# Prologue order: condition rows ahead of LoRA-A, both mixing halves behind the second convolution, their splits ahead of that sample's own

### What is the reference?

```python
def _L0_cond_ref(x, c, weight, c_weight, bias):
    out = lax.conv_general_dilated(x, weight, window_strides=(1,), padding=[(4, 4)],
            dimension_numbers=('NCH', 'OIH', 'NCH'), feature_group_count=4)     # 9 taps
    ctx = jnp.einsum('nd,od->no', c, c_weight)
    return out + ctx[:, :, None] + bias[None, :, None]

def _L0_ffn_ref(x, gate, kernel, bias, lora_A, lora_B, lora_A_shared, lora_B_shared):
    base_out = jnp.matmul(x, kernel) + bias
    A_eff = jnp.einsum('bn,nri->bri', gate, lora_A)      # "mixing": 16 LoRAs, rank 32, 2048 inputs
    B_eff = jnp.einsum('bn,nor->bor', gate, lora_B)
    Ax = jnp.einsum('bri,bti->btr', A_eff, x_flat)
    ...
```

### What was edited?

SyncE waits for the store of the condition rows and loads the first two pairs of them to `crow_bc` ahead of the shared LoRA-A and of LoRA-A. On TensorE `mix_a(1)` comes right behind `mix_a(0)`, both ahead of the third convolution. ScalarE and VectorE split all 16 pieces behind the second convolution, ahead of the splits of that sample's output (`c_high(1)`, `c_low(1)`), and SyncE stores all four quarters at sample 1. The split of the shared LoRA-A moves from ahead of the first sample's output to behind its splits.

```diff
--- before.py
+++ after.py
@@ -173,6 +173,11 @@
 
         @block.sync
         def _(sp):
+            def load_crow(k):
+                sp.dma_start(crow_bc[k % 2][:, :, :],
+                             scr["crow"][2 * k:2 * (k + 1), :].unsqueeze(0).to_broadcast([P, 2, C])
+                             ).then_inc(crow_in[k % 2], 16)
+
             sp.wait_ge(zeroed, 1)
             for q in range(PH):
                 sp.dma_start(T[q * GC:(q + 1) * GC, :, q:q + TAPS, :], a["taps"]).then_inc(taps_in, 16)
@@ -188,6 +193,9 @@
             load_x(sp, a, xb, x_in, 1)
             sp.wait_ge(crow_ok, 1)
             sp.dma_start(scr["crow"], crow[:, :]).then_inc(crow_st, 16)
+            sp.wait_ge(crow_st, 16)
+            load_crow(0)
+            load_crow(1)
             sp.dma_start(ash[:, :, :], a["laS"].rearrange("(m q) r -> m q r", q=KC)).then_inc(ash_in, 16)
             for j in range(NJ):
                 sp.dma_start(loraA[:, j, :, :], a["loraA"][j * P:(j + 1) * P, :]
@@ -195,13 +203,6 @@
             sp.dma_start(keysT[:, :], a["keysT"]).then_inc(rk_in, 16)
             sp.dma_start(wrT[:, :], a["wrT"]).then_inc(rk_in, 16)
             sp.dma_start(wr[:, :], a["wr"]).then_inc(rk_in, 16)
-            sp.wait_ge(crow_st, 16)
-
-            def load_crow(k):
-                sp.dma_start(crow_bc[k % 2][:, :, :],
-                             scr["crow"][2 * k:2 * (k + 1), :].unsqueeze(0).to_broadcast([P, 2, C])
-                             ).then_inc(crow_in[k % 2], 16)
-
             def store_la(t):
                 sp.wait_ge(fa_lo, LQ * (t + 1))
                 sp.dma_start(la[:, LQ * t:LQ * (t + 1), 0:2 * R].bitcast(F32),
@@ -214,8 +215,6 @@
                 sp.dma_start(scr["ca"][p, S2:S4 + 1].rearrange("o p f -> p o f"),
                              sums[:, :, :, :].rearrange("p o k c -> p o (k c)")).then_inc(s_st, 16)
 
-            load_crow(0)
-            load_crow(1)
             for n in range(N):
                 if n + 2 < N:
                     sp.wait_ge(conv_mm, GROUPS * (n + 1))
@@ -231,9 +230,9 @@
                                  ct[1][:, KH:KC, :].rearrange("p k c -> p (k c)")).then_inc(ct_st[1], 16)
                 if n % 2 and n + 3 < N:
                     load_crow((n + 3) // 2)
-                if n in (1, 2):
-                    store_la(2 * n - 2)
-                    store_la(2 * n - 1)
+                if n == 1:
+                    for t in range(KC // LQ):
+                        store_la(t)
                 if n == 2:
                     for i in range(2):
                         sp.wait_ge(la_st[i], 64)
@@ -383,8 +382,8 @@
             pe.wait_ge(crow_ok, 1)
             pe.wait_ge(la_src, 16 * NJ)
             mix_a(0)
+            mix_a(1)
             conv(2)
-            mix_a(1)
             pe.wait_ge(rk_ok, 1)
             pe.matmul(ps[4][0:BOT, :], wr[:, :], rko[:, :], start=True, stop=True).then_inc(rk_mm, 1)
             conv(3)
@@ -486,8 +485,6 @@
                 x_high(0, g)
             act.wait_ge(mlp_mm, 1)
             act.activation(h1[:, :], ps[6][:, 0:N], ACT.Gelu, bias=b0[:, 0:1]).then_inc(mlp_act, 1)
-            act.wait_ge(ash_in, 16)
-            act.activation(la[:, :, 2 * R:3 * R], ash[:, :, :], ACT.Copy).then_inc(w_hi, 1)
             for n in range(N):
                 if n + 1 < N:
                     for g in range(GROUPS):
@@ -495,13 +492,16 @@
                 if n == 0:
                     act.wait_ge(mlp_mm, 2)
                     act.activation(h2[:, :], ps[4][:, 0:N], ACT.Gelu, bias=b1[:, 0:1]).then_inc(mlp_act, 1)
+                if n == 1:
+                    a_high(0)
+                    a_high(1)
                 if n == 2:
-                    a_high(1)
                     act.wait_ge(soft, 3)
                     act.activation(ex[:, :], lg[:, :], ACT.Exp, bias=nmx[:, 0:1]).then_inc(soft_act, 1)
                 c_high(n)
-                if n == 1:
-                    a_high(0)
+                if n == 0:
+                    act.wait_ge(ash_in, 16)
+                    act.activation(la[:, :, 2 * R:3 * R], ash[:, :, :], ACT.Copy).then_inc(w_hi, 1)
                 if n == 3:
                     ax_copy(0)
                 elif n >= 4 and n % 2 == 0:
@@ -595,13 +595,14 @@
             dve.tensor_tensor(G[:, :].rearrange("p (b r) -> p b r", r=R8),
                               gcol[:, :].unsqueeze(2).to_broadcast([P, B, R8]),
                               mask[:, :].unsqueeze(1).to_broadcast([P, B, R8]), ALU.mult).then_inc(G_ok, 1)
-            dve.wait_ge(w_hi, 2)
-            dve.tensor_tensor(la[:, :, 3 * R:4 * R], ash[:, :, :], la[:, :, 2 * R:3 * R].bitcast(F32), ALU.subtract).then_inc(w_lo, 1)
             for n in range(N):
                 for g in range(GROUPS):
                     evict(n, g)
                     if n + 1 < N:
                         x_low(n + 1, g)
+                if n == 1:
+                    a_low(0)
+                    a_low(1)
                 if n == 2:
                     dve.wait_ge(mlp_mm, 3)
                     dve.wait_ge(small_in, 112)
@@ -612,7 +613,6 @@
                     dve.tensor_scalar(nmx[:, :], mx[:, :], -1.0, None, ALU.mult).then_inc(soft, 1)
                     dve.wait_ge(rk_mm, 1)
                     dve.tensor_copy(rko[:, :], ps[4][0:RD, :]).then_inc(rk_ok, 1)
-                    a_low(1)
                     dve.wait_ge(rk_mm, 2)
                     dve.tensor_copy(mko[:, :], ps[4][0:BOT, :]).then_inc(rk_ok, 1)
                 c_low(n)
@@ -621,8 +621,10 @@
                 if n >= N - 2:
                     first_kernel(2 * (n - N + 2))
                     first_kernel(2 * (n - N + 2) + 1)
-                if n == 1:
-                    a_low(0)
+                if n == 0:
+                    dve.wait_ge(w_hi, 2)
+                    dve.tensor_tensor(la[:, :, 3 * R:4 * R], ash[:, :, :], la[:, :, 2 * R:3 * R].bitcast(F32),
+                                      ALU.subtract).then_inc(w_lo, 1)
                 if n == 2:
                     dve.wait_ge(soft_act, 1)
                     dve.tensor_reduce(sm[:, :], ex[:, :], AX_X, ALU.add).then_inc(soft, 1)
```

### What does the profiler show before the change?

One profiled execution on the slowest core, in us unless ns is written; L12 is line 12 of the kernel. 1 busy time (PEld: TensorE's weight loads), 2 busy tenths in 40 slices (PEclk: granted clock), 3 DMA queues, 4 the chain that ended last, 5 costly groups with the idle time before them and its releaser, 6 DMA issues. The chain is left out here.

```text
span 2578.5 us, 36654 instructions
## 1 busy us (share of the span) xinstructions
PE 2468.0 (96%) x13455; PEld 2144.6 (83%) x13455; DVE 1858.7 (72%) x2763; ACT 1064.9 (41%) x1477; POOL 529.5 (21%) x880
## 2 busy tenths in 40 slices
PE   5899999799999999999999999999969999999998
PEld 5779999788878888888888888888849999999997
DVE  4466999676786776777868768668667776677666
ACT  2233434343544544443534434434434434343433
POOL 0010443143544644542002011011010000000000
PEclk8789999899999999999999999999979999999999
DMA  5787999777886987987769678777664444444442
GB/s 197 224 277 266 360 377 380 270 272 237 272 302 226 333 283 250 317 273 259 276 219 301 242 230 289 249 233 274 211 231 152 163 146 152 174 162 147 149 176 114
DMA packets 194248, 623.11 MB, mean 242 GB/s; under 512 B 27176, under 2 KB 37904, under 8 KB 180272
## 3 DMA queue, kind: packets, MB, share of 16 engines
q1 hardware_dynamic: 139248, 412.35, 46.4%
q0 software_dynamic: 41056, 142.03, 16.4%
q10 hardware_dynamic: 13824, 67.12, 6.4%
HBM read 434.33 MB, written 186.55 MB: 241 GB/s over the span
## 5 line engine op out<-in xcount | busy, mean ns | idle before, releaser
L1168 PE MATMUL bank<-kh,proj_ah 128*128 128x512 f32 x1072 | 424.1, 396 | 0.5 <-DVE kl L1024 0.4
L1168 PE MATMUL bank<-kl,proj_ah 128*128 128x512 f32 x1072 | 423.9, 395 | 0.0
L1168 PE MATMUL bank<-kh,proj_al 128*128 128x512 f32 x1072 | 423.5, 395 | 0.0
L1330 PE MATMUL bank<-wts,att_zh 128*128 128x288 f32 x2048 | 363.2, 299 | 0.6 <-DVE att_zl L1515 0.6
L1330 PEld LDWEIGHTS bank<-wts,att_zh 128*128 128x128 f32 x2048 | 299.6, 189 | 3.5 <-DVE att_zl L1515 1.0
L1168 PE MATMUL bank<-kh,ah 128*128 128x512 f32 x720 | 282.5, 392 | 10.2 <-PEq L75 6.9
L1168 PE MATMUL bank<-kh,al 128*128 128x512 f32 x720 | 283.1, 393 | 0.0
L1168 PE MATMUL bank<-kl,ah 128*128 128x512 f32 x720 | 282.5, 392 | 0.0
L1024 DVE TENSOR_TENSOR kl<-kr,kh 128x1024 fp32r<-128x1024 f32 x220 | 270.3, 1235 | 1.1 <-ACT kh L949 0.6
L949 ACT ACTIVATE kh<-kr 128x1024 fp32r<-128x1024 f32 x220 | 224.9, 1046 | 51.8 <-DMA kr<-scr_kt 27.7
L1168 PEld LDWEIGHTS bank<-kh,proj_ah 128*128 128x128 f32 x1072 | 201.6, 188 | 50.1 <-DVE kl L1024 1.6
(11 more groups left out here) (248 smaller groups left out, 4930.4 us busy)
## 6 DMA issues: line engine op xcount, KB each, us to landing
proj_ar<-scr_ca SPq DMA_DIRECT2D x134, 512.0 KB, 5.2
kr<-scr_kt SPq DMA_DIRECT2D x124, 512.0 KB, 6.9
kr<-in_kernel SPq DMA_DIRECT2D x92, 512.0 KB, 5.4
ar<-scr_ca SPq DMA_DIRECT2D x88, 512.0 KB, 5.2
fr_xb<-in_xph SPq DMA_DIRECT2D x32, 1024.0 KB, 8.7
scr_ca<-fr_sums SPq DMA_DIRECT2D x16, 2048.0 KB, 13.0
scr_z<-proj_zo ACTq DMA_DIRECT2D x64, 512.0 KB, 4.5
att_yz<-scr_yz POOLq DMA_DIRECT2D x32, 1024.0 KB, 5.0
```

Source lines behind the costliest of these rows:

```text
L1168: mm = pe.matmul(out[:, :], lhs[s % NSLOT][:, kc, :], rhs[f % 2][:, kc, :], start=(ph in (0, 4, 5) and kc == 0 and lhs is a_hi_t and rhs i ...
L1330: mm = pe.matmul(u_ps[h][:, 0:HW], lhs[:, k, :], wts[:, k, w, h * HW:(h + 1) * HW], start=(k == 0 and lhs is zh and w == 0), stop=(k == KC ...
```

### How long did it take before?

| what | value |
|---|---|
| median of 3 runs | 2584.12 us (2580.46 to 2584.82) |
| profiled execution, its own time | 2580.2 us |
| its span in the profile | 2578.5 us |
| PE busy | 2468.0 us, 96% of the span |
| DVE busy | 1858.7 us, 72% |
| ACT busy | 1064.9 us, 41% |
| DMA, mean over the span | 242 GB/s |

### What was predicted before the run?

TensorE was taken to bound the kernel nearly everywhere, but to idle in four places in the first 115 us. The terms 6.7 + 2 + 3.7 + 6.5 - 4 gave 15 us, hence 2569 us, likely 2562 to 2577.

### What happened to the run time?

New time over old: 0.9944, so faster.

| | before | after |
|---|---|---|
| median of 5 runs | 2582.09 us (2577.07 to 2584.82) | 2568.41 us (2565.22 to 2569.03) |
| ratio to before | | 0.9944, 95% interval 0.993 to 0.9958 |
| profiled execution, span | 2578.5 us | 2565.4 us |
| PE busy | 2468.0 us | 2467.2 us |

The change took 13.7 us off the median, 13.1 us off the profiled span. TensorE's busy time is the same; what went is idling.

The account below looks back on a forecast made before the run.

Parts of the forecast that it names:

- The condition rows: Start of the second convolution: the 6.7 us wait for these rows behind LoRA-A goes, and 2 us more from the clock.
- The mixing: Its 6.2 us idling for the low splits falls to about 2.5, gaining 3.7 us; pieces stay at about 1.65 us each.
- `lora_down(0)`: Its 6.5 us wait for the stores of the mix goes, with two convolutions between them instead of one.
- Against this, 4 us for the copy of the router keys' product: Ahead of the fourth convolution: TensorE idles about 4 us, as evictions and the router keys' copy come late.
- The shift lasts to the end: Later samples run with TensorE 97% busy, so the 15 us gained early should last to the end.
- The strongest way to no gain: Sixteen pieces in a row wait twice for `aoutq` stores, the router copy waits longer: 15 us given back, ending at 2586 us.

### Why was the prediction right?

The kernel went from 2582.09 to 2568.41 us, 13.7 us less; 15 us less than the 2584.12 known then was predicted, 2569 us, in 2562 to 2577. The main cause is the mixing in one piece with its splits ahead of the second sample's own: without the condition rows in front, this part alone gave a ratio of 0.9929 (0.9916 to 0.9943), as much as the whole change's 0.9944 (0.993 to 0.9958). In its trace the small products and the mixing took 21.5 us instead of 32.4, and the wait of 6.5 us for the mixing's stores was gone; a wait of 4.65 us for the copy of the router keys' product was new. The condition rows in front gave 0.9988 alone, and nothing on top of the mixing part.

By the prediction's terms the condition rows were worth 8.7 us (6.7 + 2) and the rest 6.2 (3.7 + 6.5 - 4). Timed apart they brought 4.1 and 16.8 us. That the sum came out near the measured time was therefore in part luck: it credited the wrong part, and its terms do not add. Two smaller pieces of the change, the stores all at sample 1 and the later split of the shared LoRA-A, were not timed apart.

- **The condition rows: 6.7 us of wait, and 2 us of clock, for the second convolution.** Both came: it started at 23.8 us without a wait, and took 9.03 us instead of 10.81. What failed is that this lead was counted to the end. With the rows in front alone, the wait inside the mixing grew from 6.20 to 12.13 us and the one ahead of `lora_down(0)` from 6.53 to 12.52, and 4.1 us were left on the median.
- **The mixing: 6.2 us of idling cut to 2.5, a gain of 3.7 us, the pieces at 1.65 us each.** This is the term that was mis-sized: the small products and the mixing took 33.7 us instead of 32.4, a loss of 1.3 us. The waits in them fell only from 7.26 to 5.55 us, since beside the 3.47 us inside the mixing 2.08 us stood ahead of it, for router keys that arrive behind LoRA-A; and the 128 matmuls took 27.16 us instead of 24.29. The price per piece was read off 48 matmuls that had followed a wait. Of the 128 matmuls before, 32 had run at the upper clock, in 3.9 us; after, 112 of 128 took 24.16 us at a granted clock of 0.50. Without the condition rows in front, the mixing began without a wait behind the second convolution, ran 80 matmuls at 0.127 us each, and ended 1.7 us earlier than in the whole change though it began 8.3 us later. When the waits were filled with matmuls that nobody reads, 80 of 128 ran at 0.125 us: that the waits in front cost the clock is shown by these two kernels; that filling them shortens the kernel is not: it took 2568.7 and 2569.9 us.
- **`lora_down(0)`: 6.5 us of waiting for the stores would go.** It did, all of it, and the product itself took 4.08 us instead of 5.33. It is slower behind a long wait: with the condition rows alone it took 6.34 us behind 12.52 us of waiting.
- **Against this, 4 us for the copy of the router keys' product.** The wait was 3.63 us. With this product moved behind the fourth convolution, `lora_down(0)` started 5.7 us earlier in the trace: the wait had also slowed the fourth convolution and the product.
- **The shift lasts to the end.** It did: from the fifth convolution to the projection the whole change took 375.2 us, the kernel before 376.2.
- **The strongest way to no gain**, two waits for the stores of `aoutq`, did not happen: the mixing's pieces at the lower clock were slower than the stores. It did happen, once and by 1.1 to 1.4 us, in the kernels whose mixing ran at the upper clock (without the condition rows in front, and with the waits filled). Its price was also 2 us too high: 15 us given back make 2584 us, not 2586.

The order of the splits is a part of the main cause: put back behind the second sample's splits and sums, with all else as in the change, the ratio was 0.9973 and the mixing waited 12.03 us instead of 3.47.

The lead of the condition rows ended at the third input. Its load is issued when the first convolution ends, at 23.9 us, behind LoRA-A in the same queue, and ScalarE waited for it until 37.3 us (36.6 us with the condition rows alone); the transfers ran at 349 GB/s with a DMA share of 1.03 from 30 to 40 us. An earlier second convolution does not move that issue. The Trainium skill, "DMA: Bandwidth & Descriptors", section "Queues, rings and completion order", says that each DMA engine consumes a queue's descriptors in the order of its ring; the trace is in line with it, with an input whose split began 13.4 us after its issue at 23.9.

### What carries over to other kernels?

Waits that stand one behind the other cannot be priced one by one from the trace before: for each wait that goes, ask what the engine meets next and whether that (here a load in the same queue, and VectorE's list) comes earlier too. Read the price of a matmul at the granted clock it will meet, since a wait in front of a stretch of small matmuls may cost more by the clock behind it than by its own length: here about 10 us by an estimate, for 112 matmuls at 0.216 us instead of 0.127, behind a wait of 2.1. And when two parts of a change are timed apart, the better part alone may equal the whole.

### What did the runs show that was not expected?

In none of these traces did the granted clock rise while the mixing ran. Where its small matmuls (64 columns, 128 rows, f32) began at 0.50 they stayed there, for up to 24.16 us with TensorE busy 10.00 of 10.00 us in the windows, and the clock rose in the convolution behind them. Straight behind a convolution, or behind filling matmuls, they ran at 1.00 (0.125 to 0.127 us each) until a wait. Behind a wait the clock could still fall when they had begun again: in the whole change the first 16 began at 1.00, 1 us after the wait of 2.08 us, and took 3.00 us instead of 2.00, as the clock fell to 0.50 among them. A wait of 1.06 us was followed by the lower level in the kernel before (48 in 9.89 us) and by the upper one with the condition rows alone (48 in 6.08 us), so a short wait costs it sometimes. The Trainium skill, "TensorE: Matmul & The Clock Gate", part 1, says that the throttled level is the default and that "activity releases the throttle"; two levels are what these traces show, but in none of them did the mixing release it while it lasted, for all its busy time.
